# Attention scores on a Trainium2 core: each head's products in one row half, with a separate product for the maximum's row

### Which function is being tuned?

```python
# x: [8, 56, 56, 128] float32. A spectral mixing layer (L0) makes x, then attention (L1) over 3136 tokens:
q, k, v = proj(wq, bq), proj(wk, bk), proj(wv, bv)            # 8 heads of 16 channels
scores = einsum('bhqd,bhkd->bhqk', q, k) / sqrt(16)
scores = scores + spatial_bias[|dh| + |dw|]                   # one value by the distance of the two tokens
attn = softmax(scores, axis=-1)
ctx = einsum('bhqk,bhkd->bhqd', attn, v)
out = layernorm(ctx @ wo + bo + x) * gamma + beta
```

### What was edited?

Head j now keeps its parts of q and k in row half j % 2 alone, `ks` and `qs` are half as large, and its bias is taken from the same half; for that the table `bias` is kept for both row halves, each made in one half and carried to the other by a DMA. The query-key product has 64 rows instead of 128, and the maximum's row is added by a further product of 64x32 (`pick` times `neg_rows`). The row of maxima is copied by one ScalarE instruction instead of four. `v` keeps the heads in their order, which needs fewer copies. The constant columns beside the keys and the cleared rows beside the queries are gone. In a pair that is weighed the order is bias, query-key, maxima's scores, maximum's row.

```diff
@@ -85,7 +85,8 @@
         low = [t[0:KT] for t in low_and_mean]
         y = [sb(f"y{r}", [KT, NK, HALF]) for r in range(2)]
         near = sb("near", [128, STRIPS, STRIP + 8])
-        quarter, mirror, half_plane, plane = sb("quarter", [H, W]), sb("mirror", [W, DIAG]), sb("half_plane", [W, DIAG]), sb("plane", [DIAG, DIAG])
+        quarter, mirror = y[1][0:H, 0, 0:W], y[1][0:W, 1, 0:DIAG]
+        half_plane, plane = y[1][0:W, 2, 0:DIAG], y[1][0:DIAG, 3, 0:DIAG]
         partial = [t[:, 0:W * NB].rearrange("c (w m) -> c w m", m=NB) for t in low_and_mean]
         mean = [t[:, W * NB:W * NB + W] for t in low_and_mean]
...
@@ -179,11 +180,17 @@
             pool.wait_ge(wo_clear, 1)
-            for r in range(NR):
-                pool.wait_ge(strip_split, r + 1)
-                for rows in (slice(0, 32), slice(BT, BT + 32)):
-                    nc.gpsimd.tensor_copy(w["bias"][rows, r], w["max_bias"][rows, r]).then_inc(high_copied, 1)
-            pool.wait_ge(high_copied, 2 * NR)
+            for strips in GROUPS_OF_STRIPS:
+                for r in strips:
+                    pool.wait_ge(strip_split, 2 * (r + 1))
+                    for within in range(2):
+                        rows = slice(within * BT, within * BT + 32)
+                        nc.gpsimd.tensor_copy(w["bias"][rows, within, r], w["max_bias"][rows, r]).then_inc(high_copied, 1)
+                pool.wait_ge(high_copied, 2 * (strips[-1] + 1))
+                group = slice(strips[0], strips[-1] + 1)
+                for within in range(2):
+                    made, other = slice(within * BT, within * BT + BT), slice((1 - within) * BT, (2 - within) * BT)
+                    pool.dma_start(w["bias"][other, within, group], w["bias"][made, within, group]).then_inc(w["bias_crossed"], 16)
         @block.tensor
         def _(pe):
@@ -364,6 +371,8 @@
                 nc.vector.tensor_tensor(high[0][:], high[0][:], odd[0][:], ALU.mult)
                 link(nc.vector.tensor_tensor(high[1][:], high[1][:], odd[0][:], ALU.mult))
                 after()
+                if n == 2:
+                    dve.wait_ge(planes_kept, BW * 16)
                 for im in range(2):
                     nc.vector.tensor_tensor(y[r][:, im * 2 + jt, :], low[im], high[im][:], ALU.add).then_inc(y_ready, 1)
@@ -401,8 +410,10 @@
                 for r in strips:
                     dve.wait_ge(strip_rounded, r + 1)
-                    nc.vector.tensor_tensor(block_rows(w["bias"][:, r]), near_rows(r), block_rows(w["max_bias"][:, r]),
-                                            ALU.subtract).then_inc(strip_split, 1)
+                    for within in range(2):
+                        rows = slice(within * BT + 32, within * BT + BT)
+                        nc.vector.tensor_tensor(block_rows(w["bias"][rows, within, r]), near_rows(r)[rows], block_rows(w["max_bias"][rows, r]),
+                                                ALU.subtract).then_inc(strip_split, 1)
             dve.wait_ge(thr_in, 48)
...
@@ -455,8 +466,10 @@
         XB = 3
         KTILES = 25
-        ks = [sb(f"ks{g}", [128, HG, TOK], F16) for g in range(NG)]
-        qs = [sb(f"qs{i}", [128, HG, CH], F16) for i in range(XB)]
+        ks = [sb(f"ks{g}", [128, HG // 2, TOK], F16) for g in range(NG)]
+        qs = [sb(f"qs{i}", [128, HG // 2, CH], F16) for i in range(XB)]
+        neg_rows = [sb(f"neg_rows{i}", [128, CH], F16) for i in range(2)]
+        pick = sb("pick", [128, HG, 32], F16)
         VSIZE = KTILES * HEADS * VW + 32 - VW
         v = sb("v", [128, VSIZE])
...
@@ -626,7 +633,7 @@
             def load_stack(dst, is_k, b, g, cols, done):
                 for e in range(2):
                     src = scr["stacks"][is_k, b].rearrange("h d r t -> (d r) h t")[:, g * HG + e:g * HG + HG:2, cols]
-                    sp.dma_start(dst[e * BT:e * BT + BT, e::2, :], src).then_inc(done, 16)
+                    sp.dma_start(dst[e * BT:e * BT + BT], src).then_inc(done, 16)
             def load_keys(g, first, last):
...
@@ -786,17 +793,12 @@
             pool.wait_ge(v_clear, 2)
             for e in range(2):
                 half = slice(e * BT, e * BT + BT)
-                nc.gpsimd.memset(tiles[half, 24, :, DK:VW].rearrange("p (o e) d -> p o e d", e=2)[:, :, e, :], 1.0).then_inc(v_clear, 1)
+                nc.gpsimd.memset(tiles[half, 24, :, DK:VW].rearrange("p (g j) d -> p g j d", j=HG)[:, :, 2 * e:2 * e + 2, :], 1.0).then_inc(v_clear, 1)
                 pool.wait_ge(v_clear, 3 + e)
             for t in (ctx0[:, :, CH:512], ctx1[:]):
                 nc.gpsimd.memset(t, 0.0).then_inc(tables_set, 1)
             pool.wait_ge(tables_set, 4)
-            for e in range(2):
-                beside = slice((1 - e) * BT, (2 - e) * BT)
-                for q in qs:
-                    nc.gpsimd.memset(q[beside, e::2, :], 0.0).then_inc(beside_set[2], 1)
-                pool.wait_ge(beside_set[2], (e + 1) * XB)
             for s in slots:
                 n, i = divmod(s, NP)
                 if 1 <= n <= LAST and i == 19:
...
@@ -828,41 +824,51 @@
                     pe.wait_ge(max_done, mu - MAXIMA + 1)
                 part, bank, keys = slice(e * BT, e * BT + BT), AB + mu % MAXIMA, slice(kc * CH, (kc + 1) * CH)
                 for quarter in range(4):
-                    head, first = quarter % 2 * 2 + e, bw * BT + quarter // 2 * 32
-                    last = nc.tensor.matmul(ps[32 * quarter:32 * quarter + 32, bank, 0:CH], qs[n % XB][part, head, first:first + 32],
-                                            ks[g][part, head, keys], start=True, stop=True)
+                    pair, first = quarter % 2, bw * BT + quarter // 2 * 32
+                    last = nc.tensor.matmul(ps[32 * quarter:32 * quarter + 32, bank, 0:CH], qs[n % XB][part, pair, first:first + 32],
+                                            ks[g][part, pair, keys], start=True, stop=True)
                 last.then_inc(score_ready, 1)
             def biases(ep):
                 n = ep // NP
+                if ep == 0:
+                    pe.wait_ge(w["bias_crossed"], 2 * len(range(0, NR, 3)) * 16)
                 for unit in (2 * ep, 2 * ep + 1):
                     emptied(pe, unit)
                 for quarter in range(4):
                     for unit in (2 * ep, 2 * ep + 1):
                         t, j = tile_and_head(unit)
                         bh, bw = key_blocks(t)[quarter // 2]
-                        keys = within_block(quarter, j)
-                        part = slice(2 * keys.start, 2 * keys.start + BT)
-                        nc.tensor.matmul(ps[32 * quarter:32 * quarter + 32, bank_of(unit), 0:CH], id64[part, keys],
-                                         w["bias"][part, n % NB - bh + NB - 1, NB - 1 - bw:2 * NB - 1 - bw, :], start=True, stop=True)
-
-            def query_key(unit):
-
-                n = unit // 98
-                g, (t, head) = n // NB % NG, tile_and_head(unit)
-                kb = key_blocks(t)
-                if unit % 98 == 0:
+                        nc.tensor.matmul(ps[32 * quarter:32 * quarter + 32, bank_of(unit), 0:CH], id64[half_of(j), j % 2 * 32:j % 2 * 32 + 32],
+                                         w["bias"][half_of(j), quarter % 2, n % NB - bh + NB - 1, NB - 1 - bw:2 * NB - 1 - bw, :],
+                                         start=True, stop=True)
+
+            def query_keys(ep):
+
+                n = ep // NP
+                g = n // NB % NG
+                for quarter in range(4):
+                    for unit in (2 * ep, 2 * ep + 1):
+                        t, j = tile_and_head(unit)
+                        pair = j // 2 if t < 24 else quarter // 2
+                        first = token0(*key_blocks(t)[quarter // 2]) + quarter % 2 * 32
+                        nc.tensor.matmul(ps[32 * quarter:32 * quarter + 32, bank_of(unit), 0:CH], ks[g][half_of(j), pair, first:first + 32],
+                                         qs[n % XB][half_of(j), pair, :], start=False, stop=True, skip_group_check=True)
+
+            def less_maxima(ep):
+
+                n = ep // NP
+                if ep % NP == 0:
                     pe.wait_ge(rows_copied, n + 1)
-                    if n % NB == 0:
-                        pe.wait_ge(beside_set[g], HG)
-                heads = [head] * 2 if t < 24 else [head, 2 + head]
                 for quarter in range(4):
-                    h = quarter // 2
-                    first = token0(*kb[h]) + within_block(quarter, head).start
-                    last = nc.tensor.matmul(ps[32 * quarter:32 * quarter + 32, bank_of(unit), 0:CH], ks[g][:, heads[h], first:first + 32],
-                                            qs[n % XB][:, heads[h], :], start=False, stop=True, skip_group_check=True)
-                last.then_inc(exp_ready, 1)
+                    for unit in (2 * ep, 2 * ep + 1):
+                        t, j = tile_and_head(unit)
+                        head = j if t < 24 else quarter // 2 * 2 + j
```

(66 more changed lines are left out.)

### Where does the old version spend its time?

One profiled execution on the slowest core, in us unless ns is written; L12 is line 12 of the kernel. 1 busy time (PEld: TensorE's weight loads), 2 busy tenths in 40 slices (PEclk: granted clock), 3 DMA queues, 4 the chain that ended last, 5 costly groups with the idle time before them and its releaser, 6 DMA issues.

```text
span 1298.8 us, 49076 instructions; the slowest of 8 cores (1286.1 to 1298.8 us)
## 1 busy us (share of the span) xinstructions
PE 1215.4 (94%) x20074; PEld 410.5 (32%) x20074; DVE 945.7 (73%) x3133; ACT 775.1 (60%) x1591; POOL 120.8 (9%) x117
## 2 busy tenths in 40 slices
PE   6799777999999999999999999999999999999995
PEld 3344431322223232323232322223232332323232
DVE  2443577788888888888888888888888888888213
ACT  1122125427677777777777777776767667676772
POOL 0222136400000000000000000000101010020210
PEclk9899865559999999999999999999999999999997
DMA  7826114500000000000000000000000000000000
GB/s 173 156 69 94 49 56 129 135 2 3 3 18 3 14 7 11 10 11 10 10 10 10 11 3 18 3 18 3 18 10 17 10 3 25 3 18 3 17 10 8
DMA packets 33686, 38.38 MB, mean 30 GB/s; under 512 B 8353, under 2 KB 30518, under 8 KB 33334
## 3 DMA queue, kind: packets, MB, share of 16 engines
q1 hardware_dynamic: 32710, 33.50, 10.9%
q10 hardware_dynamic: 752, 1.74, 0.8%
HBM read 26.63 MB, written 8.58 MB: 27 GB/s over the span
## 4 chain that ended last, share of the span: by engine, by line
PE 73%; issue 6%; DVE 5%; ACT 3%; POOL 0%; ACTq 0%; DVEq 0%
PE l_ps L863 24%; PE l_ps L898 19%; PE l_ps L832 13%; PE l_ps L847 12%; ACT qs L1005 2%; PE l_ps L911 1%; DVE neg_max L1063 1%; DVE summed L1051 1%; PE l_ps L914 1%; PE l_ps L926 1%; ACT branch_rows L1015 1%; PE l_ps L930 1%; DVE partial L1051 1%; PE l_ps L927 1%; ACT ctx_raw L1023 0%
## 5 line engine op out<-in xcount | busy, mean ns | idle before, releaser
L1051 DVE CUSTOM_DVE_ANT_0 summed<-l_ps,max_bias 128x448 f16<-128x448 f32 x1372 | 798.3, 622 | 155.3 <-PE l_ps L832 153.1
L1015 ACT ACTIVATE branch_rows<-l_ps 128x448 f32<-128x448 f32 x1372 | 669.0, 542 | 290.1 <-PE l_ps L863 284.9
L863 PE MATMUL l_ps<-qs,ks 128*32 128x448 f16 x5488 | 386.8, 359 | 0.0
L898 PE MATMUL l_ps<-branch_rows,v 128*32 128x448 f32 x2800 | 324.2, 539 | 4.6 <-ACT ctx_raw L1023 4.4
L832 PE MATMUL l_ps<-ks,qs 64*32 64x448 f16 x5488 | 292.8, 371 | 12.5 <-DVE partial L1051 12.1
L847 PE MATMUL l_ps<-bias,id 64*32 64x448 f16 x5488 | 260.1, 356 | 6.7 <-ACT qs L1005 3.6
L832 PEld LDWEIGHTS l_ps<-ks,qs 64*32 64x32 f16 x5488 | 101.4, 90 | 289.5 <-DVE partial L1051 273.8
L863 PEld LDWEIGHTS l_ps<-qs,ks 128*32 128x32 f16 x5488 | 82.9, 94 | 216.9 <-issue 216.9
L847 PEld LDWEIGHTS l_ps<-bias,id 64*32 64x32 f16 x5488 | 77.9, 89 | 159.2 <-issue 121.2
L1051 DVE DVE_READ_ACCUMULATOR2_ANT partial<- 128x1 f32 x1372 | 113.8, 83 | 0.0
L898 PEld LDWEIGHTS l_ps<-branch_rows,v 128*32 128x32 f32 x2800 | 83.0, 110 | 61.9 <-ACT ctx_raw L1023 10.1
(11 more groups left out here) (106 smaller groups left out, 488.6 us busy)
## 6 DMA issues: line engine op xcount, KB each, us to landing
stacks_scratch<-ctx SPq DMA_DIRECT2D x28, 224.0 KB, 2.5
near<-planes_scratch SPq DMA_DIRECT2D x64, 78.0 KB
qs<-stacks_scratch SPq DMA_DIRECT2D x28, 112.0 KB, 2.7
recip<-inverse_scratch SPq DMA_DIRECT2D x52, 56.0 KB, 2.0
samples<-in_z_h SPq DMA_DIRECT2D x2, 784.0 KB, 9.7
samples<-in_z_w SPq DMA_DIRECT2D x2, 784.0 KB, 16.6
mlp_t<-in_mlp_h_t SPq DMA_DIRECT2D x1, 1568.0 KB, 25.7
x_t_sb<-in_x_t SPq DMA_DIRECT2D x1, 1568.0 KB, 26.5
```

Source lines behind the costliest of these rows:

```text
L863: last = nc.tensor.matmul(ps[32 * quarter:32 * quarter + 32, bank_of(unit), 0:CH], ks[g][:, heads[h], first:first + 32], qs[n % XB][:, hea ...
L898: last = nc.tensor.matmul(ps[32 * j:32 * j + 32, CB, 0:CH], v[:, v0:v0 + 32], p[unit % PB][:], start=t == 0, stop=t == KTILES - 1, skip_gr ...
L1015: nc.scalar.activation(p[unit % PB][:], ps[:, bank_of(unit), 0:CH], ACT.Exp).then_inc(exp_done, 1)
L1051: nc.vector.tensor_tensor_reduce(summed[unit % 2][:], ps[:, AB + unit % MAXIMA, 0:CH], bias.rearrange("p s t -> p (s t)"), 1.0, LOWEST, AL ...
```

### How fast was the old version?

| | before |
|---|---|
| median of three runs | 1300.64 us |
| the profiled execution's own time | 1300.64 us |
| span of its slowest core (all: 1286.1 to 1298.8) | 1298.8 us |
| TensorE busy | 1215.4 us (94%) |
| VectorE busy | 945.7 us (73%) |
| ScalarE busy | 775.1 us (60%) |
| query-key products L863, 128x32 | 5488, mean 359 ns |
| maxima's scores L832, 64x32 | 5488, mean 371 ns |
| bias L847, 64x32 | 5488, mean 356 ns |
| weighting L898, 128x32, float32 | 2800, mean 539 ns |
| maximum on VectorE L1051 | 1372, mean 622 ns |
| critical chain, share of the span | L863 24%, L898 19%, L832 13%, L847 12%, L1005 2% |

### Did it help?

Change in run time: -3.9%.

| | before | after |
|---|---|---|
| time | 1300.64 us | 1247.86 and 1251.32 us |
| ratio to before, 95% interval | | 0.9609 (0.9585 to 0.9632): about 51 us less |
| the profiled execution's own time; span of its slowest core | 1300.64; 1298.8 us | 1251.32; 1249.5 us |
| first exponential, mean of 8 cores | 283.8 us | 299.2 us |
| from there to the end, mean of 8 cores | 1006.5 us | 944.3 us |

(1300.64 x 0.9609 = 1249.8 us. The table's last split is the mean span of the eight cores, 1290.3 and 1243.5 us, less the mean start of the first exponential, L1015 before and L1009 after.) The loop became 62 us shorter and the part ahead of it 15 us longer in these two profiles.

The account below looks back on a forecast made before the run. TensorE, busy 94%, was taken to set the attention loop's pace. 1300.6 - 63 (shorter periods) - 16 (ScalarE copies) = about 1222, put at 1226 us for imperfect packing; range 1205 to 1272.

Parts of the forecast that it names:

- The price of a switch: Attention loop, TensorE: each switch between half-row and full-row products costs about 0.1 us; four per period become two.
- 16 more small products per period: Attention loop: each query-key group (0.39 us) becomes two half-row groups (0.20 each); passes stay equal despite 16 more products.
- The feared limit on issuing them: Rival in the loop: small products issue at 0.25 us per eight, period 2.96, time 1368 us; chance of slower 0.08.
- VectorE should not bind: Attention loop: VectorE starts maxima 0.55 us apart, 2.2 us per period, so it should not limit the 2.56 us period.
- The term for ScalarE's four copies of the maxima's row: Chunk starts: four copies (1.91 us) become one of about 0.5, saving about 1.2 us over 13 boundaries, 16 us.
- The part ahead of the loop: Before the loop: added table subtractions and dropped copies and clearings about cancel, so no net term in the sum.
- The half-height subtractions: Ahead of the loop: 26 of about 1.15 us replace 13 full-height, adding some 15 us to VectorE, perhaps half on the path.
- the copies and clearings that fell away: Ahead of the loop: dropped column copies, clearings and value copies give back about as much as the table subtractions add.
- period -63: Attention loop: the period falls from 2.74 to about 2.56 us; over 343 periods about 63 us less.

### Why was the prediction right in direction and range, and where its terms missed?

The forecast was 1226 us (1205 to 1272), the measured time about 1250: right in direction, with the time in the range, but two thirds of the expected gain. **The main cause of the gain is that two of four switches of TensorE between half-row and full-row products are gone from each period of two pairs, in an order that leaves VectorE time to give its banks back.** The period fell from 2.74 to 2.52 us. Two runs show the two halves of this. With two more switches in each of 632 pairs and no other product, the kernel before took 1436 us, 0.106 us a switch. With the half-row products, but with the maxima's scores ahead of the query-key product in the weighted pairs as before the change, the kernel took 1284 us: only 25 of the loop's 62 us were there, and the new order gave the other 37. (The loop is the time from the first exponential to the end.)

**The price of a switch was right.** The forecast put it at 0.1 us, from distances of starts (0.20 against 0.30, 0.39 against 0.49), and the period at 2.56; measured were 0.106 and 2.52. The Trainium skill, in "TensorEngine Tiling (Array Packing)", section "Key Properties", says that a change of the tiling mode drains TensorE. The traces agree in that each change costs: 0.30 instead of 0.20 us to the next group's start.

**That 16 more small products per period cost nothing was right.** A full-row group of eight was two passes in 0.39 us, two half-row groups are 2 x 0.19. The feared limit on issuing them did not show: eight products every 0.19 us go on through eight groups in a row.

**"VectorE should not bind" was wrong as a general step.** It was argued from sums: four maxima at starts 0.55 us apart are 2.2 us in a period of 2.56. (In the trace of the kernel before they start 0.55 and 0.63 us apart in turn, 2.35 us for the four.) But VectorE works through three banks, so what counts is the distance between two groups of scores, not the sum. In the old order the faster products stand 0.96 us apart, and one unit in each period waits 0.15 us for the bank being read: period 2.68. With the maximum over 256 of 448 columns (0.42 instead of 0.62 us each) the same order ran at 2.53 us and 1226 us in all. That this equals the forecast is chance. The change escapes the wait by moving the maxima's scores behind the query-key product in the weighted pairs, 1.14 us from those before. The forecast used the new order without seeing that its number hung on it: its terms would have given the same 1226 us for the old order, which took 1284, outside its range. Here it had luck.

**The term for ScalarE's four copies of the maxima's row was mis-sized, since its saving went into other waits.** Forecast were 1.2 us at each of 13 chunk starts, 16 us. Put back into the changed kernel, four copies cost 11.9 us in the loop, 0.9 us each, so the copies themselves do cost. But TensorE's other waits at a chunk's start (for VectorE, for the copy of the context, for an exponential to empty a bank) grew: all its waits there went from 1.26 to 1.91 us per chunk. So the term's saving is not there in the net. A weighted pair took 1.75 us before and 1.76 after, another pair 0.99 and 0.77; 25 and 24 of them make 67.5 and 62.5 us per chunk, 5.0 us less. But chunk starts in the first group of heads moved from 69.98 us apart to 65.24 at best and 65.5 in the mean of the cores, only 4.5 to 4.7 less.

**The part ahead of the loop was mis-sized: forecast about 0, measured 9 to 15 us longer, 12 in the mean** (the first exponential at 296.6 to 299.2 us in three profiles, against 283.8 and 287.5 in two that have the old first part). Two steps failed. First, the forecast left out the ten transfers of the table to the other row half (eight of 312 KB, two of 104); without them the first exponential came 8 us earlier (295.1 to 286.7). The half-height subtractions, which it did count with 8 us, are worth 4 at most: with 13 of full height in their place, TensorE's wait for VectorE fell from 8.6 to 4.5 us, but its wait for the weights of the spectral layer's second branch grew from 1.1 to 6.5. Second, the copies and clearings that fell away gave back nothing. From the first part's last product to the first scores for a maximum it is 34.6 us before and 35.6 after, and from there to the first row of maxima 78.7 in both. In this second stretch TensorE and VectorE set the pace, TensorE at half its clock: with a maximum of 256 columns it is 66.8.

Sum in the forecast's terms: period -63 and copies -16, measured together -62; ahead of the loop 0, measured +9 to +15. The 62 can be worked out roughly: 343 periods at 0.21 us are 72, and 13 chunk starts give 0.65 us each back, 8.5, which makes 64.

### What carries over to other kernels?

Read the price of a sequence of small products from the distances between group starts, split by which kind follows which: means and busy shares hide a fixed 0.1 us between kinds, and sixteen half-row products of the same kind as their neighbours can be cheaper than eight full-row ones that take the same passes. When such a change makes one engine faster, look at every ring of buffers between it and the next engine and compare the distance of refills with the time until a buffer is free, not the sums of busy time. Waits at a stage's edge that end at another engine don't shrink with the faster one; count a saving there only after asking what ends next.

### What did the runs show that was not expected?

A wait that a change removes and a wait that it would have brought can be nearly the same size: 0.2 us a period for the switches, 0.15 for the bank, so that the order of the maxima's scores and the query-key product in the weighted pairs decided over 37 us.

TensorE's granted clock was 0.50 of full (the 1.2 GHz level) in the whole stretch of the maxima ahead of the loop, although TensorE was counted busy for 36 of each 40 us. On this core it was still 0.50 from 300 to 306 us, when the first exponential started, 0.92 from 306 to 312, and full from 312 on; TensorE was busy 5.9 and 5.6 us in the two stretches of 6 us, and without a break from 312 to 350. Busy time by engine and stretch (PE, PEld, DVE, ACT, POOL, then the clock), after the change:

```profile
220.00:260.00 40.00, 36.14 (x222) 10.37 (x226) 26.43 (x93) 8.94 (x17) 11.96 (x14) 0.50 0.50 141
260.00:300.00 40.00, 36.22 (x266) 13.04 (x254) 30.90 (x112) 4.08 (x13) 0.00 (x0) 0.50 0.10 21
...
400.00:600.00 200.00, 194.31 (x5437) 77.51 (x5429) 177.62 (x620) 142.84 (x308) 3.42 (x3) 1.00 0.05 11
```
